# Adjacency pieces loaded ahead of the transposes of probabilities, single row loads, and a split last tile

### Which function is being tuned?

```python
def gat_layer(x, W, adj):                 # x [3327, 512], W [512, 1024], adj [3327, 3327], about 1% ones
    Wh, Ws = jnp.split(x @ W, 2, axis=-1)
    a = softmax(Wh @ Ws.T, axis=-1) * adj
    return leaky_relu(a @ Wh + x, 0.01)

h = gat_layer(gat_layer(x, W_stack[0], adj), W_stack[1], adj)
x = layernorm(x + h)
xw = maximum(sign(x), 0) @ sign(weight).T
x = layernorm(x + relu(adj @ xw))
```

### What was edited?

It has five parts. In the attention stage each load of an adjacency piece stands ahead of the transpose that it stood behind. The rows of layer 1's projection were loaded two pairs per window in the last windows of layer 0, and the last pair at the start of the projection; now four pairs are loaded one at a time in layer 0's last windows, and the others one per pair inside the projection. The bfloat16 adjacency rows for the binary layer were loaded two per window in two windows; now the first four are loaded one per window in four windows. The joining of the weight peaks on VectorE comes three windows later. And the last row tile of the binary layer is summed in two halves of 256 columns in two banks, each half is normalised on its own, and the halves are stored by ScalarE's and SP's queues.

```diff
@@ -622,11 +622,11 @@
             for i in range(LOADS_AHEAD, J):
                 load_x(sp, i)
             turn_x(sp, 3)
-        else:
-            load_x(sp, J - 1)
         for i in range(J):
             if i >= 3:
                 turn_keys(sp, i - 3)
+            if layer > 0 and i + 4 < J:
+                load_x(sp, i + 4)
             if 2 * i >= RING:
                 turn_x(sp, 2 * i)
             if i >= 3:
@@ -1040,12 +1040,12 @@
         for w in range(windows + STEPS + 2):
             i, step = pair_of(w), step_of(w)
             if 0 <= w - 1 < windows:
-                turn_probs(w - 1, 0)
                 if w < windows:
                     load_adj(w, 1)
-                turn_probs(w - 1, 1)
+                turn_probs(w - 1, 0)
                 if w + 1 < windows:
                     load_adj(w + 1, 0)
+                turn_probs(w - 1, 1)
             if ahead and piece_windows.get(w - 3, -1) == pieces - 1:
                 ahead["send_w_peak"](sp)
             if ahead and piece_windows.get(w - 5, -1) == pieces - 1:
@@ -1085,19 +1085,19 @@
                 ending = w - (windows - STEPS)
                 if 2 <= ending < 5:
                     binary["load_products"](sp, ending - 2)
-                elif ending in (5, 6, 12, 13):
-                    n = (5, 6, 12, 13).index(ending)
-                    binary["load_adj16"](sp, 2 * n)
-                    binary["load_adj16"](sp, 2 * n + 1)
+                elif 5 <= ending < 9:
+                    binary["load_adj16"](sp, ending - 5)
+                elif ending in (12, 13):
+                    binary["load_adj16"](sp, 2 * ending - 20)
+                    binary["load_adj16"](sp, 2 * ending - 19)
             else:
                 for t, u in late_tiles(w, 4, 5):
                     store(t)
-                behind = w - (windows - STEPS) - LAG - 1
-                if w >= windows and w - windows < RING:
+                if 0 <= w - windows < RING:
                     ahead["turn_x"](sp, w - windows)
-                if 0 <= behind < WIDE:
-                    ahead["load_x"](sp, 2 * behind)
-                    ahead["load_x"](sp, 2 * behind + 1)
+                for n, at_end in enumerate((LAG + 1, STEPS, STEPS + 2, STEPS + 3)):
+                    if w == windows - STEPS + at_end:
+                        ahead["load_x"](sp, n)
     def sign_bank(t):
         return out_bank(1) if t < binary["made_here"] else banks[:, (2, 6)[t % 2]]
 
@@ -1510,7 +1510,7 @@
                         ahead["peak_of_pieces"](dve)
                 elif w - 1 in piece_windows:
                     ahead["piece_lo"](dve, piece_windows[w - 1] - pieces)
-                if piece_windows.get(w - 7, -1) == pieces - 1:
+                if piece_windows.get(w - 10, -1) == pieces - 1:
                     ahead["join_w_peaks"](dve)
                     ahead["scale_w"](dve)
                 if w == windows - 2:
@@ -1584,6 +1585,9 @@
 
     def out_bank(t):
         return banks[:, (0, 1, 4, 5, 3, 7)[t % OUT_RING]]
+
+    def end_bank(t, side):
+        return out_bank(t)[:, 0:F] if side == 0 else banks[:, 2, 0:F]
 
     def scores_past(sp, step):
         sp.wait_ge(products_made, (layers * J - 1) * (7 * WIDE + 2) + 7 * (step + 1))
@@ -1641,6 +1645,8 @@
 
         for t in range(ADJ16_RING, T):
             load_adj16(sp, t)
+        sp.wait_ge(rows_done, T)
+        sp.dma_start(out[(T - 1) * P:T * P, F:2 * F], y_rows[:, 1, F:2 * F]).then_inc(out_stored[1], 16)
         if_low_bits(sp, split_tiles)
         for b in (0, 1):
             sp.wait_ge(stored[b], 16 * J * layers)
@@ -1689,7 +1695,15 @@
             pe.wait_ge(adj16_loaded[t % ADJ16_RING], 16 * (t // ADJ16_RING + 1))
             if t >= OUT_RING:
                 pe.wait_ge(rows_done, t - OUT_RING + 1)
-            add_products(t, range(T)).then_inc(sums_done, 1)
+            if t < T - 1:
+                add_products(t, range(T)).then_inc(sums_done, 1)
+                continue
+            for side, done in ((0, half_summed), (1, sums_done)):
+                for k in range(T):
+                    last = pe.matmul(end_bank(t, side),
+                                     adj16(t)[:, k // 2, k % 2 * P:(k % 2 + 1) * P], home(k)[:, side],
+                                     start=(k == 0), stop=(k == T - 1))
+                last.then_inc(done, 1)
         if_low_bits(pe, split_tiles)
 
     def act_program(act):
@@ -1709,6 +1723,10 @@
         def finish_tile(t, b, done):
             act.wait_ge(var_made, done + t + 1)
             act.activation(std[:, b, 1:2], std[:, b, 0:1], ACT.Sqrt).then_inc(std_made, 1)
+            if done == 0 and t == T - 1:
+                act.wait_ge(end_half_done, 1)
+                act.dma_start(out[t * P:(t + 1) * P, 0:F], y_rows[:, b, 0:F]).then_inc(out_stored[b], 16)
+                return
             act.wait_ge(rows_done, done + t + 1)
             act.dma_start(out[bass.ds(t * P, P), :], y_rows[:, b]).then_inc(out_stored[b], 16)
             if before_end(t, 2, T):
@@ -1755,14 +1773,34 @@
             dve.wait_ge(std_made, done + t + 1)
             chain.link(dve.reciprocal(std[:, b, 2:3], std[:, b, 1:2]))
             if from_tile(t, 2):
-                dve.wait_ge(out_stored[b], landed(t - 2, b) + stores)
+                dve.wait_ge(out_stored[b], landed(t - 2, b) + stores + (16 * b if done else 0))
             dve.tensor_scalar(y_rows[:, b], work[:, b], stats[:, b, 6:7], std[:, b, 2:3],
                               ALU.subtract, ALU.mult).then_inc(rows_done, 1)
             assert chain.done == LINKS
 
+        def finish_end(t, b):
+            links = Chain(dve, end_chain)
+            parts = [slice(side * F, (side + 1) * F) for side in (0, 1)]
+            dve.wait_ge(y_loaded[b], landed(t, b))
+            links.link(dve.tensor_scalar(work[:, b], y_in[:, b], rstd[:, t:t + 1], None, ALU.mult))
+            for side, summed, count in ((0, half_summed, 1), (1, sums_done, t + 1)):
+                dve.wait_ge(summed, count)
+                links.link(dve.scalar_tensor_tensor(out=work[:, b, parts[side]], in0=end_bank(t, side), scalar=0.0,
+                                                    in1=work[:, b, parts[side]], op0=ALU.max, op1=ALU.add))
+                links.link(dve.bn_stats(end_stats[:, side], work[:, b, parts[side]]))
+            dve.memset(waited[:], 0.0)
+            links.link(dve.bn_aggr(stats[:, b, 6:8], end_stats[:].rearrange("p s n -> p (s n)")))
+            dve.tensor_scalar(std[:, b, 0:1], stats[:, b, 7:8], EPS, None, ALU.add).then_inc(var_made, 1)
+            dve.wait_ge(std_made, t + 1)
+            links.link(dve.reciprocal(std[:, b, 2:3], std[:, b, 1:2]))
+            dve.wait_ge(out_stored[b], landed(t - 2, b))
+            for side, done in ((0, end_half_done), (1, rows_done)):
+                dve.tensor_scalar(y_rows[:, b, parts[side]], work[:, b, parts[side]], stats[:, b, 6:7], std[:, b, 2:3],
+                                  ALU.subtract, ALU.mult).then_inc(done, 1)
+
         def split_tiles():
             for b in (0, 1):
-                dve.wait_ge(out_stored[b], 16 * (T // 2))
+                dve.wait_ge(out_stored[b], 16 * (T // 2) + 16 * b)
             for g, group in enumerate(GROUPS):
                 dve.wait_ge(products_loaded[g], 16 * (group.stop - group.start))
             dve.wait_ge(products_kept, T)
```

More of the change, by code:

```diff
@@ L1544, in binary_layer @@
              "low_bits_ready", "adj_hi_made", "adj_lo_made", "sums_done", "var_made", "std_made",
-             "rows_done", "dve_chain", "products_wide", "adj_loaded")
+             "rows_done", "dve_chain", "products_wide", "adj_loaded", "half_summed", "end_chain", "end_half_done")
     (roots, rstd_made, low_bits_found, low_bits_gathered, low_bits_max,
      low_bits_ready, adj_hi_made, adj_lo_made, sums_done, var_made, std_made,
-     rows_done, own, products_wide, adj_loaded) = (sem(f"{n}_b") for n in names)
+     rows_done, own, products_wide, adj_loaded, half_summed, end_chain, end_half_done) = (sem(f"{n}_b") for n in names)
     products_loaded = [sem(f"products_loaded{i}_b") for i in range(3)]
@@ L1567, in binary_layer @@
     std = small("std_b", [P, 2, 4], F32)
+    end_stats = small("end_stats_b", [P, 2, 6], F32)
     waited = small("waited_b", [P, 1], F32)
@@ L1723, in split_tiles @@
             for b in (0, 1):
-                act.wait_ge(out_stored[b], 2 * 16 * (T // 2))
+                act.wait_ge(out_stored[b], 2 * 16 * (T // 2) + 16 * b)
         load_y(0, 0)
@@ L1733, in act_program @@
         for b in (0, 1):
-            act.wait_ge(out_stored[b], 16 * (T // 2))
+            act.wait_ge(out_stored[b], 16 * (T // 2) + 16 * b)
     def dve_program(dve):
@@ L1744, in finish_tile @@
             stores = 16 * done // 2
-            chain.tile(done + t)
+            chain.tile(done + t - (1 if done else 0))
             dve.wait_ge(y_loaded[b], landed(t, b) + stores)
@@ L1778, in dve_program @@
         dve.wait_ge(rstd_made, 1)
```

(3 more changed lines are left out.)

### Where does the old version spend its time?

One profiled execution on the slowest core, in us unless ns is written; L12 is line 12 of the kernel. 1 busy time (PEld: TensorE's weight loads), 2 busy tenths in 40 slices (PEclk: granted clock), 3 DMA queues, 4 the chain that ended last, 5 costly groups with the idle time before them and its releaser, 6 DMA issues.

```text
span 2149.4 us, 38691 instructions
## 1 busy us (share of the span) xinstructions
PE 2110.1 (98%) x13260; PEld 1295.3 (60%) x13260; DVE 1592.3 (74%) x4057; ACT 908.2 (42%) x2047; POOL 689.5 (32%) x623
## 2 busy tenths in 40 slices
PE   6999999999999999999999999999999999999998
PEld 2456666666666666664446666666666666665444
DVE  7987877788877778876986776776677776767465
ACT  5764344444444444443765344344434443443000
POOL 2853223232223233222863232333323332322000
PEclk9999999999999999999999999999999999999999
DMA  7998878788878687769998987888878978779794
GB/s 216 213 222 155 175 154 164 157 155 161 169 151 166 154 165 159 161 138 236 204 211 183 184 162 165 162 167 172 168 155 171 169 161 181 158 157 220 218 304 133
DMA packets 779526, 380.18 MB, mean 177 GB/s; under 512 B 642880, under 2 KB 701376, under 8 KB 777664
## 3 DMA queue, kind: packets, MB, share of 16 engines
q1 hardware_dynamic: 768512, 341.89, 73.8%
q0 software_dynamic: 3328, 22.16, 7.0%
q10 hardware_dynamic: 7488, 13.63, 1.8%
HBM read 206.24 MB, written 59.11 MB: 123 GB/s over the span
## 4 chain that ended last, share of the span: by engine, by line
PE 91%; DVE 3%; DMA 2%; issue 1%; ACT 1%; SPq 1%; POOL 0%; DVEq 0%; ACTq 0%; POOLq 0%
PE banks L1157 38%; PE banks L1126 31%; PE banks L783 10%; PE banks L1661 7%; PE banks L1135 3%; DMA adj_rows_a<-adj_rows 1%; PE banks L1115 1%; PE banks L605 1%; DVE halves_a L1385 1%; DMA values<-x_rows 0%; DMA probs_t_a<-halves_a 0%; DVE row_a L1340 0%; SPq L1002 0%; DVE adj_low L1453 0%; DVE w_p L725 0%
## 5 line engine op out<-in xcount | busy, mean ns | idle before, releaser
L1157 PE MATMUL banks<-values,probs_t_a 128*128 128x512 f16 x4056 | 961.2, 380 | 7.3 <-DMA probs_t_a<-halves_a 4.2
L1323 POOL TENSOR_TENSOR row_a<-row_a,adj_rows_a 128x512 f32<-128x512 f32 (+1 forms) x364 | 456.7, 1269 | 1163.7 <-ACT row_a L1245 1133.6
L1157 PEld LDWEIGHTS banks<-values,probs_t_a 128*128 128x128 f16 x4056 | 397.3, 98 | 382.2 <-issue 9.6
L1237 ACT ACTIVATE row_a<-banks 128x256 f32<-128x256 f32 x468 | 177.3, 379 | 628.6 <-PE banks L1126 609.1
L1126 PE MATMUL banks<-keys_t,q_even_a 128*128 128x256 f16 x3528 | 430.9, 273 | 1.8 <-DVE peaks_a L1340 1.1
L1385 DVE SCALAR_TENSOR_TENSOR halves_a<-row_a,halves_a 128x512 f16<-128x512 f32 (+1 forms) x364 | 272.5, 749 | 192.1 <-ACT halves_a L1260 189.7
L1126 PEld LDWEIGHTS banks<-keys_t,q_even_a 128*128 128x128 f16 x3528 | 343.8, 98 | 102.5 <-DVE peaks_a L1340 4.9
L1126 PE MATMUL banks<-keys_t,q_odd_a 128*128 128x256 f16 x3024 | 370.0, 273 | 4.4 <-DVE peaks_a L1340 1.8
L1245 ACT ACTIVATE row_a<-row_a,shift_a,scales 128x512 f32<-128x512 f32 (+1 forms) x364 | 281.4, 774 | 174.0 <-DVE shift_a L1375 173.9
L1126 PEld LDWEIGHTS banks<-keys_t,q_odd_a 128*128 128x128 f16 x3024 | 294.3, 98 | 92.1 <-DVE peaks_a L1340 6.0
L1407 DVE SCALAR_TENSOR_TENSOR acc_a<-acc_a,factor_a,banks 128x512 f32<-128x512 f32 x312 | 232.8, 746 | 106.1 <-PE banks L1157 99.3
(11 more groups left out here) (131 smaller groups left out, 1482.7 us busy)
## 6 DMA issues: line engine op xcount, KB each, us to landing
adj_rows_a<-adj_rows SPq DMA_DIRECT2D x312, 256.0 KB, 3.2
adj_t<-adj_blocks POOLq DMA_DIRECT2D x104, 208.0 KB, 3.9
keys_t<-adj_t SPq DMA_DIRECT2D x26, 832.0 KB, 7.9
x_rows_a<-x_rows SPq DMA_DIRECT2D x52, 256.0 KB, 3.6
s_rows<-sum_rows_p SPq DMA_DIRECT2D x24, 512.0 KB, 3.1
values<-x_rows SPq DMA_DIRECT2D x13, 512.0 KB, 5.4
adj_rows_a<-adj_rows SPq DMA_DIRECT2D x52, 128.0 KB, 2.7
x_mid<-x_rows_a SPq DMA_DIRECT2D x26, 256.0 KB, 3.4
```

What stands on the lines that cost most here:

```text
L1157: last = pe.matmul(out_bank(u), probs_t[:, turned_slot(w), u, ph * tiles + j, :], values[:, 4 * step_of(w) + j, vh, :], start=(j == 0 and ...
L1237: act.activation(quarter(w, u, odd), as_quarter(bank(w, SET_A)), ACT.Copy).then_inc(scores_copied, 1)
L1323: pool.tensor_tensor(piece, piece, adj_rows[:, n % ADJ_RING, 0:width(w)], ALU.mult).then_inc(masked, 1)
```

### How long did it take before?

| what | before |
|---|---|
| median of 3 executions | 2152.29 us |
| profiled execution, its own time | 2151.31 us |
| its span in the profile | 2149.4 us |
| TensorE matmul busy | 2110.1 us (98%) |
| VectorE busy | 1592.3 us (74%) |
| ScalarE busy | 908.2 us (42%) |
| GpSimd busy | 689.5 us (32%) |
| DMA queue of SP and ScalarE (q1) | 341.89 MB, 73.8% of 16 engines' span |
| chain that ended last | PE 91%, VectorE 3%, DMA 2% |
| one load of an adjacency piece, 256 KB | 3.2 us from issue to landing |

### What did the forecast say?

TensorE was taken to set the time, busy for 2110.1 of 2149.4 us. The terms summed to about 6.5 us off 2152.3 us, or 0.3%, for a forecast of 2146 us, range 2138 to 2155.

### Faster or slower?

The edit hardly moved the run time (-0.14%).

The changed kernel takes 2149.69 us (median, 2145.18 to 2154.42), the kernel before 2152.6 us in the same series: a ratio of 0.9986, with a 95% interval of 0.9979 to 0.9992. That is 2.9 us, or 0.14%, faster. The two profiled executions lie further apart, with spans of 2149.4 and 2144.3 us, because the changed kernel's profiled execution, at 2146.40 us, was one of its faster ones. These 5.1 us can be followed stage by stage.

What follows compares the result with a forecast made beforehand.

Steps and rivals of the forecast that it cites:

- That TensorE bounds the kernel and only its waits can be won: Whole kernel: TensorE is busy for 2110.1 of 2149.4 us, so only the 39 us in which it waits can be won.
- The end of layer 0: Accumulator wait of 3.0 us behind a 6.35 us adjacency load: earlier adjacency load and moved row loads give 2.5 us back.
- The end of layer 1: Probability transpose of 7.14 us behind pairs of bfloat16 adjacency loads: spreading them gives 2 to 3 us of the wait back.
- The waits for row maxima: Attention stages, 2.9 us of TensorE waits: earlier adjacency pieces remove about 1 us.
- The last tile: Tail of the binary layer: split halves two 0.69 us links, overlaps matmuls, adds two instructions; about 0.5 us gained.
- That everywhere else earlier loads only move slack: Everywhere outside the counted waits and tail: earlier loads only move slack, so they add nothing to the 6.5 us gain.
- the nine row pairs: Second projection, the way to end slower: pairs come late, each costing 3 us, for about 2173 us; slower had chance 0.09.

### Why was the prediction right in the total and wrong in its terms?

The main cause of the outcome: the attention stages and the hand-over (from layer 1's last value matmuls to the binary layer's first matmul) became about 12 us shorter in the trace, by the order of the adjacency loads and the spreading of the bfloat16 loads, and the moved row loads lengthened the second projection from 124.3 to 130.6 us. With the row loads put back alone and all else changed, the kernel took 2140.3 us, a ratio of 0.9957 (0.9943 to 0.997), against 0.9986 (0.9979 to 0.9992) for the whole change. With the old order of adjacency loads put back alone the ratio was 1.0005 (0.9996 to 1.0014), and with the bfloat16 loads put back alone 1.0006 (0.9997 to 1.0015), so without either of these two the net gain is gone. The later joining of the weight peaks and the split last tile were not timed by themselves.

The forecast of 2146 us, within 0.5%, was right against 2149.69 us measured, but in part by luck: it expected a gain of about 6.5 us and no loss, and the 2.9 us measured are what is left of a gain about twice as large and a loss that the sum did not hold.

**That TensorE bounds the kernel and only its waits can be won** was nearly right, and what was missing made the terms too small. A wait of about 3 us cost more than itself, because the matmuls behind it ran at a lower granted clock. These stretches (length; busy time and counts of TensorE's matmuls, its weight loads, VectorE, ScalarE and GpSimd; granted clock; DMA share; GB/s) show it, before the change at the end of layer 0, and after it in the second projection:

```profile
990.90:1000.40 9.50, 9.45 (x36) 3.94 (x37) 5.29 (x12) 1.67 (x3) 0.00 (x0) 0.82 1.07 252
```

```profile
1028.20:1034.00 5.80, 5.78 (x15) 2.08 (x16) 5.70 (x5) 3.85 (x5) 5.72 (x4) 0.52 1.09 227
1034.00:1040.00 6.00, 6.00 (x29) 2.74 (x28) 5.29 (x4) 4.10 (x6) 3.02 (x4) 1.00 1.12 264
```

The 36 matmuls after the 3.04 us wait took 9.63 us before the change, and the same 36 took 7.94 us after it, at a clock of 1.00: the wait cost 4.7 us. In the projection the 3.34 us stall was followed by 5.8 us at 0.52 of the clock, near the lower of the two levels (1.2 of 2.4 GHz), which cost another 2.9 us. The Trainium skill, page "TensorE: Matmul & The Clock Gate", section "Part 1: The HAM clock gate", says that the throttled clock is the default and that activity releases it; the trace agrees with its 0.52 behind the stall.

**The end of layer 0** (forecast: 2.5 us back, by the earlier adjacency load and the moved row loads together). The wait fell by 2.6 us, and 1.7 us of slow clock went with it. The mechanism was right, and either of the two moves is enough for it. These are the 36 value matmuls behind that wait in the kernel before, the changed one, the one with the row loads put back and the one with the order of the adjacency loads put back:

```profile
990.96 9.63 PE L1157 MATMUL banks<-values,probs_t_a 128*128 128x512 f16 x36 [3.04 <-DVE acc_a L1407]
```

```profile
985.20 7.94 PE L1157 MATMUL banks<-values,probs_t_a 128*128 128x512 f16 x36 [0.45 <-DVE acc_a L1407]
```

```profile
984.91 7.94 PE L1158 MATMUL banks<-values,probs_t_a 128*128 128x512 f16 x36 [0.46 <-DVE acc_a L1408]
```

```profile
991.23 7.94 PE L1157 MATMUL banks<-values,probs_t_a 128*128 128x512 f16 x36 [0.46 <-DVE acc_a L1407]
```

The whole attention stage of layer 0 fell by 6.7 us, from 852.4 to 845.7 us; about 3 us of this lie before its end, and the sum had only 1 us for waits there. What the stage needs besides its end is the order: with the row loads put back it stayed at 845.2 us, with the order put back alone it took 851.4 us.

**The end of layer 1** (forecast: 2 to 3 us). It gave 4.4 us: 2.5 us less waiting for transposed probabilities, and the rest again mostly clock (0.66 between 1991 and 1996 us before the change, where 12 matmuls behind a wait of 3.44 us took 4.37 us, against 2.75 us after it). With the bfloat16 loads alone put back to pairs the hand-over took 23.2 us instead of 19.1 us, and the total 1.0006 of before, so the mechanism was right and the term was too small.

**The waits for row maxima** (forecast: about 1 us). They fell by 1.5 us, and another 1.1 us of short waits before the score matmuls, which have no releaser in the trace of before, are not in the one of after. With the order of the adjacency loads put back alone the two were 3.5 and 1.2 us, so the earlier pieces did it.

**The last tile** (forecast: 0.5 us shorter). The links did become shorter, and the last store was issued earlier, 2.7 instead of 3.0 us after the last matmul. The step that failed is that shorter links make a shorter tail: the stores' own time stood in no term. The last packets of the two halves landed 3.4 us after SP's issue, where the whole tile had landed 2.3 us after its own, and the tail is 0.8 us longer, 6.55 against 5.76 us. The queues at the end (packets, MB, share of 16 engines; then KB and us to landing), in the changed kernel and in the one before:

```profile
q10 hardware_dynamic: 144, 0.13, 4.2%
q1 hardware_dynamic: 144, 0.13, 3.9%
q8 instruction: 1, 0.02, 0.8%
...
result<-y_rows_b ACTq DMA_DIRECT2D x1, 128.0 KB, 1.9
result<-y_rows_b SPq DMA_DIRECT2D x1, 128.0 KB, 3.4
```

```profile
q10 hardware_dynamic: 144, 0.26, 17.7%
...
result<-y_rows_b ACTq DMA_DIRECT2D x1, 256.0 KB, 2.3
```

What is new besides the halves is a fetch of instructions, one packet of 16 KB on queue q8. It began 0.66 us after SP's issue and took 1.33 us, and the last 16 packets of 1 KB of the stores, 8 of each half, began only when it ended; all the others had landed 1.8 us after the issue. In all seven kernels with this part such a fetch, of 1.1 to 1.6 us, lies there, the late packets start within 0.02 us of its end, and the tail is 6.4 us or more. With a last landing after 1.8 us the tail would be about 4.9 us, an estimate from these packets. So the fetch, and not the halving, is the likely cause of the longer tail; no run moved it, and why it falls there is not shown.

**That everywhere else earlier loads only move slack** is the step that cost most. The prediction named the nine row pairs that are now loaded inside the second projection as the way to end slower, at 3 us for each, for about 2173 us. One stall of TensorE came, by another path, and 6.3 us in all:

- VectorE works in program order. It waited 3.1 us for the second row pair, now loaded three windows later than before, and behind that wait stood layer 0's last sums and the factors without which ScalarE can't begin the projection's copies. With that pair alone sent two windows earlier the projection took 127.0 us; 0.85 us of this is a shorter stall of TensorE, and most of the rest is that the matmuls behind it ran at a clock of 1.00 and not 0.52.
- Three row loads now leave together as the projection starts. In the five kernels where they do, GpSimd began the first sum from which the keys are made 4.2 to 6.1 us after its input was there. With seven pairs loaded early, and so without this bunch, it was 2.6 us, and the projection took 124.5 us; the other six pairs stayed inside the loop and cost nothing that shows.
- SP's queue passed the delay on to TensorE: the transpose of row tile 6 stood behind the transposes of the first keys, 10 us after its rows were ready, in the changed kernel. With the row transposes put ahead of the key transposes the projection took 125.5 us, although both delays were still there.

How the bunched loads hold GpSimd back is not settled. The work of VectorE and ScalarE does not make the difference by itself: with the second pair early and with seven pairs early, both ran the same instructions in this stretch, at most 0.4 us apart, yet GpSimd began at 1011.70 and at 1008.35 us. What differs is the traffic: in the 5 us behind the recorded end of GpSimd's reduction over the partitions, which stands before the sum, the DMA engines were busy for a share of 1.00 in the first kernel and 0.00 in the second. But traffic by itself is not enough either: with all row loads put back the share was 0.94, and GpSimd began 0.1 us after its input. There VectorE stood idle around GpSimd's start for 4.36 us, and ScalarE had just stood idle for 3.27 us, so the two together remain possible, and no run parts them. The Trainium skill, page "SBUF — State Buffer", section "Who interferes with whom", says that a VectorE instruction with two inputs in SBUF contends with a GpSimd instruction that reads there. The trace agrees for the length of the sums (1.56 us for the first one with seven pairs early, beside such an instruction, against 0.72 us alone), but not for these starts: with the second pair early GpSimd began 1.7 us after VectorE's last instruction of that stretch had ended (1009.98 against 1011.70 us), and with seven pairs early it began in the middle of one.

### What carries over to other kernels?

Before loads are moved later in a queue, look up in the trace of each engine what stands behind the instruction that uses them in that engine's own program order: here a 3.1 us wait of an engine that was off the critical path held up factors that another stage began with. Look at the wait itself and not only at its stage: here the time of the whole stage hid that either of two moves alone removed the wait at its end. Price a wait of TensorE by what its matmuls take afterwards too, by the granted clock of the stretch behind it. And when several moves are made at once, time them one by one: here one part of five gave back two thirds of what the other parts won (0.14% instead of 0.43%).

### What did the runs show of the hardware?

- The length of a wait alone did not decide whether the clock fell. After 1.63 us of waiting (and 0.18 us more behind it), in the kernel with the old order of adjacency loads put back, the granted clock was 0.66 over 5 us; after 2.49 us, in the kernel with the second row pair early, it stayed at 1.00. The two stretches, in the columns explained above:

```profile
495.00:500.00 5.00, 4.42 (x24) 3.11 (x25) 3.82 (x14) 1.16 (x4) 0.00 (x0) 0.66 0.82 168
```

```profile
1026.50:1033.00 6.50, 6.49 (x31) 2.96 (x31) 6.01 (x6) 5.48 (x7) 6.34 (x6) 1.00 1.11 222
```

- GpSimd's reduction over the partitions is recorded with 0.38 us, yet the sum that follows it began no sooner than 6.6 us after its recorded end, in any trace, and with three row loads bunched at the start of the projection it was 9 to 11 us. In these longer cases the input was there for 4 us or more, and the wait stands as "issue". The Trainium skill, page "Perfetto Trace Analysis", section "GPSIMD Engine Instruction", says to treat the recorded span of a GpSimd instruction as unreliable; these rows agree.
- A fetch of instructions seems to have held up the end of a store. In all seven kernels with two half stores one packet of 16 KB of instructions took 1.1 to 1.6 us, the last 8 to 16 packets of the stores (1 KB each) began within 0.02 us of its end, and the last landed 3.3 to 4.0 us after the last issue, all others within 1.8 us. In the kernel before, without such a fetch at that place, the whole tile landed in 2.3 us.
